# Six gelu buffers with an order of their own, and no idle matmuls in TensorE's gaps

## The chip, the cores and the metric

One Trainium2 chip; the same program runs on all 8 cores, each on 2 of the 16 images, with no traffic between cores. The metric is device microseconds of the slowest core. Engines: PE (TensorE, matmuls and transposes into PSUM), DVE (VectorE), ACT (ScalarE), POOL (GpSimd), SP (SyncE, which here only issues DMAs).

## The reference

Input x of 16 x 64 x 56 x 56, float32; two blocks, each a convolution-like mixer and a feed-forward part over tokens (pixels), with normalisations over the 64 channels (`_ln_c`, `_ln_t`).

```python
x = x + _L0_conv_ref(_ln_c(x), L0_conv_W)      # channel attention from a 64-state circuit on the mean
t = _to_tokens(x)
t = t + _L0_ffn_ref(_ln_t(t), ...)             # 8 experts, each token weighted by its top 2
x = _from_tokens(t, x)
x = x + _L1_conv_ref(_ln_c(x), ...)            # four binarised 5-tap convs, dilation 1 and 2
t = _to_tokens(x)
t = t + _L1_ffn_ref(_ln_t(t), ...)             # gelu FFN on the top half of the tokens only
x = _from_tokens(t, x)

# inside _L0_ffn_ref, for each expert
h = jax.nn.gelu(xf @ w1 + bb1, approximate=False)
y = h @ w2 + bb2
acc = acc + we[:, None] * y
# inside _L1_ffn_ref
_, idx = jax.lax.top_k(weights, k)
```

## The kernel before

Each core holds its two images as 128 partitions (2 x 64 channels) by 3136 pixels, in 7 chunks of 448 pixels. All work is cut into stages `(name, chunk, ...)`. The table `TIMETABLE` gives each stage a due time that a planner made; `order()` sorts the stages by it into the list `ORDER`, and every engine's program is a loop over `ORDER` that emits its own stages in that sequence. So the table only sets the order on each engine; nothing waits for a due time. Between engines semaphores do the waiting.

The stages that matter here, with their lines:

- `tc(l, k)` (L932, or L930 as pure transposes) turns chunk k to tokens for normalisation layer l (1 to 4) and centres it; `sq` (ACT, L802), `vsum` (DVE, L1170), `rstd` (POOL, L758, or `guess` and `newton` on ACT and DVE) and `mulT` (DVE, L1188) normalise; `back(l, k)` (PE, L940) turns it back; `evac` (ACT, L816 or L818) copies it out.
- The circuit of the channel attention (`circ_z`, `circ_vec`, PE L954 to L960) needs the sums of all 7 chunks; `x1(k)` (DVE, L1221) applies it, and layer 2 starts from `x1`.
- The gate of the experts: `glog`, `glog_turn` on PE (L973, L981), then `gate_scale` to `gate` on DVE. `cw_rows(g)` (PE, L999) turns the weights of a group of chunks (0; 1 and 2; 3 to 6), `store(g)` writes them to memory and `cast(k, q)` (SP queue) reads them back broadcast over channels, two experts at a time, into a ring of two chunks.
- An expert e of chunk k: `up(k, e)` (PE, L1009) fills a pair of PSUM banks, Z0 or Z1; `gelu(k, e)` (ACT, L878) reads it into a buffer of `G`; `down(k, e)` (PE, L1018) reads that into bank O0 or O1; `mulw(k, e)` (DVE, L1292) multiplies by the routing weights; `acc(k, e)` (POOL, L767) adds. 56 of each.
- `conv(k)` (PE, L1035) needs layer 3 of its chunk and both neighbours; then layer 4, `resid` (POOL, L773); `rlog` (PE, L1047) computes the routing numbers, `select`, `digit_count`, `decide` find the border of the top half in 8 rounds between DVE and PE, `mask...` and `out_...` apply it. The second FFN (`fup` L1009, `fgelu` L878, `fdown` L1089) fills PE in between. It shares the ring `G`.

`gelu` number n waits until the `down` of number n - `G_RING` is done:

```python
if n >= G_RING:
    old = line("gelu", "fgelu")[n - G_RING]
    full(act, *(("down", *old[1:]) if old[0] == "gelu" else ("fdown", old[1], F_HALVES - 1)))
```

The stage `idle` is a matmul on zeros whose result nobody reads. There are 23 of them in the order: 18 between the layer-1 `back`s and `tc(2, 0)`, one before `back(4, 1)`, four in the routing part and between the output steps. Five of them also wait for a stage of `IDLE_AFTER`. Eight more (`IDLE_FIRST`, L903) run at the start of the program. `HOMES` says which PSUM bank each stage uses.

Of the kernel before, what the change touches and what calls it, by code (L numbers as in the profile page):

```python
# [20 lines left out]
T = ROWS * W  # L21
CHUNKS = PIX // T
# [23 lines left out]
SQ_RING, NT_RING, G_RING, TMP_RING = 2, 3, 4, 3  # L46
# [31 lines left out]
def const_tables():  # L78
# [18 lines left out]
    for m in range(16):  # L97
# [24 lines left out]
        (0, 0): 45.71, (0, 1): 48.04, (0, 2): 49.42, (0, 3): 52.14, (0, 4): 53.29, (0, 5): 55.1, (0, 6): 56.25,  # L122
        (0, 7): 57.78, (1, 0): 60.5, (1, 1): 61.65, (1, 2): 62.8, (1, 3): 64.34, (1, 4): 65.49, (1, 5): 68.21,
        (1, 6): 69.36, (1, 7): 74.0, (2, 0): 75.11, (2, 1): 78.44, (2, 2): 79.73, (2, 3): 81.39, (2, 4): 82.54,
        (2, 5): 85.59, (2, 6): 86.74, (2, 7): 88.24, (3, 0): 92.1, (3, 1): 93.25, (3, 2): 94.58, (3, 3): 95.73,
        (3, 4): 98.45, (3, 5): 99.6, (3, 6): 100.75, (3, 7): 101.9, (4, 0): 106.97, (4, 1): 109.69, (4, 2): 110.84,
        (4, 3): 111.99, (4, 4): 113.14, (4, 5): 114.29, (4, 6): 115.5, (4, 7): 117.36, (5, 0): 118.47, (5, 1): 124.64,
        (5, 2): 125.8, (5, 3): 126.95, (5, 4): 128.1, (5, 5): 129.25, (5, 6): 130.4, (5, 7): 131.64, (6, 0): 139.97,
        (6, 1): 142.69, (6, 2): 143.84, (6, 3): 144.99, (6, 4): 146.14, (6, 5): 148.81, (6, 6): 149.96, (6, 7): 151.68,
    },  # L130
    "back": {
        (1, 0): 9.84, (1, 1): 11.67, (1, 2): 12.57, (1, 3): 14.69, (1, 4): 15.3, (1, 5): 16.53, (1, 6): 17.14,
        (2, 0): 28.3, (2, 1): 37.62, (2, 2): 47.28, (2, 3): 52.68, (2, 4): 59.09, (2, 5): 65.52, (2, 6): 69.47,
        (3, 0): 102.46, (3, 1): 123.03, (3, 2): 139.37, (3, 3): 143.45, (3, 4): 147.23, (3, 5): 151.04, (3, 6): 160.02,
        (4, 0): 156.96, (4, 1): 165.44, (4, 2): 166.91, (4, 3): 168.92, (4, 4): 170.31, (4, 5): 172.67, (4, 6): 176.0,
    },
    "border": {
        (): 201.2,
    },
    "cast": {  # L140
        (0, 1): 43.25, (0, 2): 44.85, (0, 3): 46.45, (1, 0): 54.29, (1, 1): 55.89, (1, 2): 57.49, (1, 3): 59.09,
        (2, 0): 60.69, (2, 1): 62.29, (2, 2): 63.89, (2, 3): 65.49, (3, 0): 86.11, (3, 1): 87.71, (3, 2): 89.31,
        (3, 3): 90.91, (4, 0): 92.51, (4, 1): 94.11, (4, 2): 95.71, (4, 3): 97.31, (5, 0): 98.91, (5, 1): 100.51,
        (5, 2): 102.11, (5, 3): 103.71, (6, 0): 107.99, (6, 1): 109.95, (6, 2): 113.46, (6, 3): 117.17,
    },
    "centre": {
        (2, 5): 55.56, (2, 6): 62.12, (3, 0): 92.36, (3, 1): 100.76, (3, 2): 119.47, (3, 3): 129.42, (3, 4): 135.9,
        (4, 0): 146.59, (4, 1): 157.99,
# [23 lines left out]
        (0,): 180.83, (1,): 190.83,  # L172
    },
    "columns_read": {
        (0,): 182.05, (1,): 192.74,
    },
    "conv": {
        (0,): 132.11, (1,): 149.56, (2,): 152.94, (3,): 151.58, (4,): 155.48, (5,): 163.51, (6,): 167.44,
    },
    "conv_read": {  # L180
        (0,): 133.62, (1,): 151.34, (2,): 155.28, (3,): 154.07, (4,): 156.99, (5,): 165.3, (6,): 168.95,
    },
    "cw_read": {
        (0,): 40.52, (1,): 51.56, (2,): 83.38,
    },
    "cw_rows": {
        (0,): 39.87, (1,): 50.46, (2,): 82.25,
    },
    "decide": {
        (0,): 182.84, (1,): 186.08, (2,): 188.43, (3,): 190.78, (4,): 193.34, (5,): 195.66, (6,): 198.01, (7,): 200.36,  # L190
    },
    "digit_count": {
        (0,): 182.29, (1,): 185.53, (2,): 187.88, (3,): 190.23, (4,): 192.79, (5,): 195.11, (6,): 197.46, (7,): 199.81,
    },
    "down": {
        (0, 0): 35.0, (0, 1): 43.35, (0, 2): 45.52, (0, 3): 48.76, (0, 4): 49.56, (0, 5): 53.21, (0, 6): 54.01,
        (0, 7): 55.54, (1, 0): 56.34, (1, 1): 58.19, (1, 2): 60.57, (1, 3): 62.1, (1, 4): 62.9, (1, 5): 66.05,
        (1, 6): 66.85, (1, 7): 71.81, (2, 0): 72.61, (2, 1): 75.32, (2, 2): 76.12, (2, 3): 78.83, (2, 4): 79.63,
        (2, 5): 83.7, (2, 6): 84.5, (2, 7): 86.35, (3, 0): 87.15, (3, 1): 89.0, (3, 2): 92.25, (3, 3): 93.05,
        (3, 4): 95.76, (3, 5): 96.56, (3, 6): 98.41, (3, 7): 99.21, (4, 0): 104.8, (4, 1): 105.6, (4, 2): 107.45,  # L200
        (4, 3): 108.25, (4, 4): 110.96, (4, 5): 111.76, (4, 6): 113.61, (4, 7): 115.46, (5, 0): 116.27, (5, 1): 121.33,
        (5, 2): 122.12, (5, 3): 123.56, (5, 4): 124.36, (5, 5): 127.07, (5, 6): 127.87, (5, 7): 129.4, (6, 0): 136.81,
        (6, 1): 137.61, (6, 2): 139.9, (6, 3): 141.75, (6, 4): 142.55, (6, 5): 145.47, (6, 6): 147.76, (6, 7): 148.62,
    },
    "evac": {
        (1, 0): 10.43, (1, 1): 12.51, (1, 2): 13.16, (1, 3): 15.28, (1, 4): 15.89, (1, 5): 17.12, (1, 6): 17.73,
        (2, 0): 29.15, (2, 1): 38.75, (2, 2): 48.06, (2, 3): 53.27, (2, 4): 59.68, (2, 5): 66.65, (2, 6): 70.6,
        (4, 0): 157.55, (4, 1): 166.03, (4, 2): 167.56, (4, 3): 169.51, (4, 4): 171.38, (4, 5): 173.74, (4, 6): 176.59,
    },
    "fdown": {  # L210
        (0, 0): 161.52, (0, 1): 176.53, (1, 0): 182.88, (1, 1): 184.73, (2, 0): 173.2, (2, 1): 175.05, (3, 0): 195.7,
        (3, 1): 198.05, (4, 0): 203.44, (4, 1): 204.38, (5, 0): 191.99, (5, 1): 200.4, (6, 0): 187.08, (6, 1): 189.43,
    },
    "ffn": {
        (0,): 177.48, (1,): 185.71, (2,): 176.03, (3,): 199.0, (4,): 206.96, (5,): 201.35, (6,): 190.38,
    },
    "fgelu": {
        (0, 0): 159.91, (0, 1): 175.11, (1, 0): 180.98, (1, 1): 182.44, (2, 0): 170.46, (2, 1): 172.82, (3, 0): 191.85,
        (3, 1): 195.32, (4, 0): 201.9, (4, 1): 202.82, (5, 0): 190.93, (5, 1): 194.4, (6, 0): 179.33, (6, 1): 184.79,
    },  # L220
    "fup": {
        (0, 0): 158.9, (0, 1): 174.1, (1, 0): 179.97, (1, 1): 181.43, (2, 0): 169.45, (2, 1): 171.81, (3, 0): 188.48,
        (3, 1): 194.25, (4, 0): 198.95, (4, 1): 196.6, (5, 0): 186.13, (5, 1): 193.39, (6, 0): 178.32, (6, 1): 183.78,
    },
    "gate": {
        (0,): 39.17, (1,): 47.7, (2,): 79.39,
    },
    "gate_both": {
        (0,): 37.81, (1,): 45.37, (2,): 75.9,
# [5 lines left out]
        (): 12.26,  # L235
    },
    "gate_exp": {
        (0,): 29.73, (1,): 41.46, (2,): 72.88,
    },
    "gate_first": {  # L240
        (0,): 33.92, (1,): 42.02, (2,): 70.93,
    },
    "gate_max": {
        (0,): 28.98, (1,): 40.25, (2,): 69.29,
    },
    "gate_scale": {
        (0,): 28.7, (1,): 33.07, (2,): 38.93, (3,): 37.57, (4,): 52.19, (5,): 61.16, (6,): 69.01,
    },
    "gate_second": {
        (0,): 36.87, (1,): 43.61, (2,): 74.26,  # L250
    },
    "gate_sum": {
        (0,): 38.55, (1,): 46.57, (2,): 78.1,
    },
    "gelu": {
        (0, 0): 33.94, (0, 1): 34.86, (0, 2): 36.91, (0, 3): 37.83, (0, 4): 39.19, (0, 5): 45.22, (0, 6): 46.64,
        (0, 7): 49.72, (1, 0): 50.64, (1, 1): 54.17, (1, 2): 55.09, (1, 3): 58.25, (1, 4): 60.63, (1, 5): 64.81,
        (1, 6): 65.73, (1, 7): 68.76, (2, 0): 69.68, (2, 1): 71.04, (2, 2): 71.96, (2, 3): 74.74, (2, 4): 75.66,
        (2, 5): 78.08, (2, 6): 79.0, (2, 7): 81.54, (3, 0): 82.46, (3, 1): 84.66, (3, 2): 86.41, (3, 3): 89.06,
        (3, 4): 90.91, (3, 5): 91.83, (3, 6): 94.96, (3, 7): 95.88, (4, 0): 98.47, (4, 1): 101.75, (4, 2): 102.67,  # L260
        (4, 3): 104.69, (4, 4): 106.11, (4, 5): 107.51, (4, 6): 110.16, (4, 7): 111.08, (5, 0): 113.67, (5, 1): 115.52,
        (5, 2): 118.17, (5, 3): 119.09, (5, 4): 120.53, (5, 5): 122.28, (5, 6): 126.27, (5, 7): 127.19, (6, 0): 131.34,
        (6, 1): 132.26, (6, 2): 134.6, (6, 3): 135.52, (6, 4): 139.52, (6, 5): 141.81, (6, 6): 145.14, (6, 7): 147.38,
    },
    "gelu_table": {
        (0,): 31.94, (1,): 43.72, (2,): 76.58,
    },
    "glog": {
        (0,): 24.99, (1,): 31.73,
    },  # L270
    "glog_read": {
        (0,): 27.58, (1,): 35.78,
    },
    "glog_rows": {
        (0,): 26.11, (1,): 33.44,
    },
    "glog_turn": {
        (0,): 26.83, (1,): 34.1,
    },
    "guess": {  # L280
        (1, 1): 7.78, (1, 3): 11.06, (1, 5): 14.08, (2, 0): 26.61, (2, 1): 28.95,
    },
    "idle": {
        (0,): 13.01, (1,): 13.37, (2,): 13.73, (3,): 14.09, (4,): 15.74, (5,): 17.58, (6,): 17.94, (7,): 18.3,
        (8,): 19.36, (9,): 20.4, (10,): 20.76, (11,): 21.12, (12,): 21.48, (13,): 21.84, (14,): 22.2, (15,): 22.56,
        (16,): 22.92, (17,): 23.28, (18,): 164.87, (19,): 191.43, (20,): 201.5, (21,): 201.86, (22,): 207.69,
    },
    "low": {
        (3, 0): 104.74, (3, 1): 125.72, (3, 2): 141.59, (3, 3): 145.3, (3, 4): 149.45, (3, 5): 152.78, (3, 6): 161.98,
    },  # L290
    "mask": {
        (): 203.59,
# [1154 lines left out]
```

## Time and profile before

| | us |
|---|---|
| median of 3 runs | 223.65 (222.4 to 225.43) |
| the profiled execution | 222.97 |
| its span, first to last instruction, slowest core (core 4) | 220.9 |
| spans of the 8 cores | 218.8 to 220.9 |
| PE busy in the span of core 4 | 202.3 (92%) |
| DVE, ACT, POOL busy | 154.2, 127.4, 117.3 |

The span is that of the instructions on one core; the time of the execution has a start and an end around it. Times within the trace count from the span's start. PE's ends are modelled and its matmuls overlap, so the start of one group to the start of the next is the better price of a stage that runs without a gap; "x8" is a count of matmul instructions, of which an `up`, a `down` and a `back` have 4 each and a `tc` has 8 or 4. In brackets stands the idle time of the engine before a row, and what ended it. The granted clock is 1.00 at 2.4 GHz and 0.50 at 1.2 GHz.

### The profile page before, as it was taken

The numbers are of one execution on the slowest core, as the hardware profiler recorded it, in microseconds if no ns is written. First come the engines' busy times: TensorE is split into PE (matmuls) and PEld (weight loads), VectorE is DVE, ScalarE is ACT, GpSimd is POOL, SyncE is SP. The second block draws the span as 40 slices with busy tenths as digits, with TensorE's granted clock in tenths as the row PEclk, the third lists the DMA queues.
The fourth block names the chain that finished last, engine by engine and source line by source line (L and its number), as shares of the span: only waits on it lengthen the run. The fifth ranks groups of instructions, "written<-read, shape, count | busy, mean of one in ns | idle before, by whom it ended". The sixth has DMA issues, their size and how long they took to land. (4 is left out here: it accounts for less than half of the span.)

```text
span 220.9 us, 3835 instructions; the slowest of 8 cores (218.8 to 220.9 us)
## 1 busy us (share of the span) xinstructions
PE 202.3 (92%) x1227; PEld 91.7 (42%) x1227; DVE 154.2 (70%) x369; ACT 127.4 (58%) x187; POOL 117.3 (53%) x95
## 2 busy tenths in 40 slices
PE   7977797998999999969999999999999999999890
PEld 4854462433344323323333334433665633344450
DVE  1595889997886995177565577789988522766675
ACT  2564288885636976444853754577464567343570
POOL 6560004138899455559498399397669971000043
PEclk9999999999999999999999999999999999999997
DMA  6940000063689101499999300000000000000016
GB/s 151 270 163 4 0 0 1 8 157 103 152 224 257 36 0 23 95 224 229 231 233 229 95 1 3 1 0 0 3 3 0 3 0 0 3 0 0 1 42 251
DMA packets 10547, 17.66 MB, mean 80 GB/s; under 512 B 1200, under 2 KB 10272, under 8 KB 10528
## 3 DMA queue, kind: packets, MB, share of 16 engines
q1 hardware_dynamic: 10384, 17.29, 31.5%
q8 instruction: 10, 0.16, 0.3%
q10 hardware_dynamic: 144, 0.13, 0.2%
q14 instruction: 9, 0.07, 0.1%
HBM read 15.61 MB, written 1.81 MB: 79 GB/s over the span
## 5 line engine op out<-in xcount | busy, mean ns | idle before, releaser
L767 POOL TENSOR_TENSOR x<-x,weighted 128x448 f32<-128x448 f32 x56 | 64.1, 1147 | 31.7 <-DVE weighted L1292 27.1
L878 ACT ACTIVATE gelu<-up,w_first 128x896 f32<-128x896 f32 x56 | 54.5, 1004 | 30.1 <-PE up L1009 19.0
L758 POOL TENSOR_TENSOR rstd<-var_sum,minus_half 112x8 f32<-112x8 f32 x23 | 37.7, 1645 | 30.7 <-DVE var_sum L1170 30.4
L1009 PE MATMUL up<-norm,w_first 64*128 64x448 f32 x224 | 52.9, 573 | 0.8 <-ACT gelu L878 0.4
L1018 PE MATMUL bank_O<-gelu,w_more 128*64 128x448 f32 x224 | 50.4, 555 | 2.8 <-DVE weighted L1292 2.2
L1292 DVE SCALAR_TENSOR_TENSOR weighted<-bank_O,w_first,weight_bcast 128x448 f32<-128x448 f32 x56 | 37.3, 681 | 19.2 <-PE bank_O L1018 13.3
L1009 PEld LDWEIGHTS up<-norm,w_first 64*128 64x128 f32 x224 | 18.5, 185 | 28.2 <-issue 27.4
L1170 DVE TENSOR_REDUCE var_sum<-square 112x8 f32<-112x520 f32 x28 | 19.0, 690 | 10.0 <-ACT square L802 9.5
L1018 PEld LDWEIGHTS bank_O<-gelu,w_more 128*64 128x64 f32 x224 | 13.1, 135 | 29.8 <-issue 28.6
L778 POOL TENSOR_TENSOR x<-x,x_in 128x448 f32<-128x448 f32 x3 | 4.0, 1370 | 30.0 <-DVE x_in L1378 30.0
L802 ACT ACTIVATE square<-bank_T 112x512 f32<-112x512 f32 x15 | 8.9, 595 | 19.0 <-PE bank_T L932 10.5
L878 ACT ACTIVATE gelu<-up,w_more 128x896 f32<-128x896 f32 x14 | 13.8, 1006 | 6.4 <-PE up L1009 3.3
L940 PE MATMUL bank_N<-const_early,norm_tok 112*128 112x112 f32 x100 | 14.9, 272 | 1.1 <-DVE norm_tok L1188 1.1
L940 PEld LDWEIGHTS bank_N<-const_early,norm_tok 112*128 112x128 f32 x100 | 9.9, 140 | 13.6 <-issue 9.3
L1009 PE MATMUL up<-norm,w_more 64*128 64x448 f32 x56 | 14.0, 584 | 0.0
L1089 PE MATMUL bank_O<-gelu,w_more 128*64 128x448 f32 x56 | 13.4, 562 | 0.5 <-ACT gelu L878 0.5
L1188 DVE SCALAR_TENSOR_TENSOR norm_tok<-bank_T,rstd 112x512 f32<-112x512 f32 x15 | 10.3, 688 | 3.4 <-POOL rstd L758 3.3
L818 ACT ACTIVATE norm<-bank_N 128x448 f32<-128x448 f32 x14 | 7.6, 542 | 6.7 <-PE bank_N L940 6.7
L1035 PE MATMUL bank_O<-stack,conv_stack 128*32 128x448 f16 x196 | 10.7, 357 | 0.0
L1197 DVE TENSOR_TENSOR stack<-bank_N,stack 64x448 f16<-64x448 f32 x14 | 8.7, 622 | 2.4 <-ACT stack L824 2.1
L802 ACT ACTIVATE square<-up 112x512 f32<-112x512 f32 x10 | 6.0, 598 | 7.0 <-PE up L932 7.0
L884 ACT ACTIVATE x_in<-bank_O,w_more 128x448 f32<-128x448 f32 x7 | 4.4, 629 | 9.5 <-PE bank_O L1089 9.5
(171 smaller groups left out, 249.6 us busy)
## 6 DMA issues: line engine op xcount, KB each, us to landing
weight_bcast<-cw_scratch SPq DMA_DIRECT2D x54, 224.0 KB, 6.9
x_in<-x SPq DMA_DIRECT2D x7, 224.0 KB, 6.3
out<-x SPq DMA_DIRECT2D x7, 224.0 KB, 2.1
w_more<-more SPq DMA_DIRECT2D x1, 626.5 KB, 10.2
w_first<-weights SPq DMA_DIRECT2D x1, 596.0 KB, 9.2
const_late<-late SPq DMA_DIRECT2D x1, 228.5 KB, 7.3
const_early<-early ACTq DMA_DIRECT2D x1, 128.0 KB, 3.6
cw_scratch<-cw_rows SPq DMA_DIRECT2D x1, 112.0 KB, 3.2
```

The source lines that it names most:

```text
L758: pool.tensor_tensor(RS[:, layer - 1, k, :], VS[:, layer - 1, k, :], HALF_NEG[0:TL, :], ALU.pow).then_inc(s_rs, 1)
L767: pool.tensor_tensor(chunk(X2, k), chunk(X2 if e else X1, k), TMP[:, slot(TMP_RING, "mulw", k, e), :], ALU.add).then_inc(s_acc, 1)
L802: act.activation(SQ[:, n % SQ_RING, :, 1:C + 1], flat("tc", layer, k)[0:TL, :].rearrange("p (g c) -> p g c", c=C), ACT.Square).then_inc(s_ ...
L878: act.activation(G[:, n % G_RING, :, :], Z[BANK[stage]][:, :, 0:T], func, bias=bias[:, e:e + 1]).then_inc(s_free[BANK[stage]], 1)
L940: last = pe.transpose(flat(*stage)[:, j * TL:(j + 1) * TL], NTK[:, slot(NT_RING, "mulT", layer, k), j * P:(j + 1) * P], ident[0:TL, 0:TL])
L1009: last = pe.matmul(Z[BANK[stage]][:, i, 0:T], w[h, e, :], src[h, k * T:(k + 1) * T], start=True, stop=True)
L1018: last = pe.matmul(flat(*stage)[C * i:C * i + C, 0:T], W2E[:, e, :], G[:, HIDDEN["gelu", k, e] % G_RING, i, :], start=True, stop=True)
L1035: last = pe.matmul(flat(*stage)[g:g + 2 * CO, 0:T], CWS[:, hv, n, :], S3[:, i, r0:r0 + ROWS, c0:c0 + W], start=n == 0, stop=n == len(OFFSE ...
L1089: last = pe.matmul(flat(*stage)[C * i:C * i + C, 0:T], FW2[:, h, :], G[:, HIDDEN["fgelu", k, h] % G_RING, i, :], start=h == 0, stop=h == F ...
L1170: dve.tensor_reduce(VS[:, layer - 1, k, :], SQ[:, slot(SQ_RING, "sq", layer, k), :, with_eps], AX.X, ALU.add).then_inc(s_vs, 1)
L1188: dve.scalar_tensor_tensor(NTK[:, n % NT_RING, :].rearrange("p (g c) -> p g c", c=C), flat("tc", layer, k)[0:TL, :].rearrange("p (g c) -> ...
L1292: dve.scalar_tensor_tensor(TMP[:, n % TMP_RING, :], flat("down", k, e)[:, 0:T], col["b2c"][:, e:e + 1], BCW[:, k % BCW_RING, e, :], ALU.ad ...
```

## The change

`G_RING` goes from 4 to 6, so `G` grows by two buffers. The table of due times is a new one, and with it the order of stages on all engines and the banks of `HOMES` change; no stage of the computation is added or taken away. The 23 `idle` stages leave the table, and `IDLE_AFTER` is empty; the eight at the program's start stay. Cut to its core:

```diff
-SQ_RING, NT_RING, G_RING, TMP_RING = 2, 3, 4, 3
+SQ_RING, NT_RING, G_RING, TMP_RING = 2, 3, 6, 3
...
     "conv": {
-        (0,): 132.11, (1,): 149.56, (2,): 152.94, (3,): 151.58, (4,): 155.48, (5,): 163.51, (6,): 167.44,
+        (0,): 102.23, (1,): 112.56, (2,): 152.03, (3,): 155.44, (4,): 156.8, (5,): 162.49, (6,): 163.85,
...
     "cw_rows": {
-        (0,): 39.87, (1,): 50.46, (2,): 82.25,
+        (0,): 40.88, (1,): 52.57, (2,): 79.44,
...
     "down": {
...
-        (5, 7): 129.4, (6, 0): 136.81,
-        (6, 1): 137.61, (6, 2): 139.9, (6, 3): 141.75, (6, 4): 142.55, (6, 5): 145.47, (6, 6): 147.76, (6, 7): 148.62,
...
+        (5, 2): 123.82, (5, 3): 128.36, (5, 4): 131.07, (5, 5): 133.8, (5, 6): 134.6, (5, 7): 137.31, (6, 0): 140.02,
+        (6, 1): 140.82, (6, 2): 142.78, (6, 3): 143.58, (6, 4): 146.29, (6, 5): 147.09, (6, 6): 148.94, (6, 7): 149.74,
...
     "fup": {
-        (0, 0): 158.9, (0, 1): 174.1, (1, 0): 179.97, (1, 1): 181.43, (2, 0): 169.45, (2, 1): 171.81, (3, 0): 188.48,
-        (3, 1): 194.25, (4, 0): 198.95, (4, 1): 196.6, (5, 0): 186.13, (5, 1): 193.39, (6, 0): 178.32, (6, 1): 183.78,
+        (0, 0): 147.99, (0, 1): 150.64, (1, 0): 171.93, (1, 1): 183.66, (2, 0): 181.31, (2, 1): 184.51, (3, 0): 177.84,
+        (3, 1): 186.87, (4, 0): 189.22, (4, 1): 193.92, (5, 0): 173.54, (5, 1): 174.4, (6, 0): 196.27, (6, 1): 191.57,
...
     "rstd": {
...
-        (2, 5): 58.89, (2, 6): 66.6, (3, 0): 96.84, (3, 1): 108.08, (3, 2): 123.03, (3, 3): 132.75, (3, 4): 141.08,
-        (3, 5): 138.36, (3, 6): 157.03, (4, 0): 152.89, (4, 1): 162.44, (4, 2): 160.83, (4, 3): 164.22, (4, 4): 165.83,
-        (4, 5): 169.66, (4, 6): 173.49,
...
+        (3, 5): 144.33, (3, 6): 156.38, (4, 0): 118.8, (4, 1): 137.59, (4, 2): 157.99, (4, 3): 160.89, (4, 4): 163.19,
+        (4, 5): 168.99, (4, 6): 170.6,
...
     "x1": {
-        (0,): 23.19, (1,): 22.59, (2,): 23.79, (3,): 21.99, (4,): 24.39, (5,): 24.99, (6,): 26.2,
+        (0,): 21.99, (1,): 23.79, (2,): 23.19, (3,): 22.59, (4,): 25.0, (5,): 28.24, (6,): 26.18,
...
-IDLE_AFTER = {
-    2: ("vsum", 1, 6), 3: ("vsum", 1, 5), 16: ("x1", 3), 17: ("x1", 3), 18: ("vsum", 4, 4),
-}
+IDLE_AFTER = {}
...
-    "idle": {
-        "Z0": [(0,), (1,), (2,), (3,), (4,), (5,), (6,), (7,), (8,), (9,), (10,), (11,), (12,), (13,), (14,), (15,),
-            (16,), (17,)],
-        "Z1": [(18,)],
-        "O1": [(19,), (22,)],
-        "T": [(20,), (21,)],
     },
```

The order of PE around three places, read off the two tables:

- between `cw_rows(2)` and `down(3, 2)`, before: `up(3,1)`, `down(2,5)`, `down(2,6)`, `up(3,2)`, `down(2,7)`, `down(3,0)`, `up(3,3)`, `down(3,1)`, `up(3,4)`, `up(3,5)`, `tc(3,0)`; after: `up(3,1)`, `tc(3,1)`, `back(3,0)`, `down(2,3)`, `up(3,2)`, `down(2,4)`, `down(2,5)`, `up(3,3)`, `up(3,4)`, `down(2,6)`, `down(2,7)`, `up(3,5)`, `down(3,0)`, `down(3,1)`, `up(3,6)`, `up(3,7)`, `tc(3,2)`, `back(3,1)`
- from `conv(6)` to `rlog(0)`, before: `back(4,3)`, `fup(2,0)`, `back(4,4)`, `tc(4,6)`, `fup(2,1)`, `back(4,5)`, `fdown(2,0)`, `fup(0,1)`, `fdown(2,1)`, `back(4,6)`, `fdown(0,1)`; after: `back(4,1)`, `tc(4,5)`, `back(4,2)`, `tc(4,6)`, `back(4,3)`, `back(4,4)`, `back(4,5)`, `fup(1,0)`, `back(4,6)`, `fup(5,0)`, `fup(5,1)`
- before `down(0, 2)` the new order has six stages that came after it: `back(2,2)`, `back(2,3)`, `tc(2,5)`, `up(0,7)`, `up(1,0)`, `up(1,1)`

## Rows read from the trace of the kernel before

**Rows 1.** The cores view: span and mean granted TensorE clock of a core.
```profile
core 4: 220.9 us, clock 0.993
```
**Rows 2.** Busy time by stretch, core 4: PE, PEld, DVE, ACT, POOL (instructions), clock, DMA.
```profile
25.00:30.00 5.00, 5.00 (x44) 3.97 (x45) 4.80 (x12) 3.05 (x8) 0.00 (x0) 1.00 0.00 0
...
45.00:90.00 45.00, 43.78 (x214) 15.42 (x212) 36.46 (x65) 30.22 (x39) 30.80 (x26) 1.00 0.47 117
90.00:96.00 6.00, 4.47 (x22) 1.62 (x20) 1.01 (x3) 2.91 (x3) 1.67 (x2) 1.00 0.77 160
96.00:155.00 59.00, 58.19 (x328) 21.97 (x328) 41.98 (x66) 35.05 (x44) 44.47 (x37) 1.00 0.49 110
155.00:187.00 32.00, 31.40 (x301) 16.78 (x293) 20.01 (x34) 18.28 (x30) 22.14 (x17) 1.00 0.00 1
```
**Rows 3.** Waits, core 4: who waited for whom, us in total, times, longest.
```profile
DVE weighted L1292 <- DMA weight_bcast<-cw_scratch: 5.0, 1, 5.0
ACT gelu L878 <- PE bank_O L1018: 4.0, 6, 1.4
PE bank_O L1018 <- DVE weighted L1292: 2.2, 2, 1.7
```
**Rows 4.** PE's timeline, core 4: start, us; a conv, a back, a tc; a fup.
```profile
159.71 1.55 PE L1035 MATMUL bank_O<-stack,conv_stack 128*32 128x448 f16 x28
161.20 0.60 PE L940 MATMUL bank_N<-const_early,norm_tok 112*128 112x112 f32 x4
161.64 0.60 PE L930 MATMUL bank_T<-const_early,x 128*112 128x128 f32 x4
...
178.73 1.02 PE L1009 MATMUL up<-norm,w_more 64*128 64x448 f32 x4
```
**Rows 5.** PE's timeline, core 4, at idle matmuls and behind them.
```profile
21.62 1.50 PE L948 MATMUL up<-idle_work 128*128 128x448 f16 x7
23.77 0.54 PE L948 MATMUL up<-idle_work 128*128 128x448 f16 x2 [0.65 <-DVE x L1221]
24.87 1.13 PE L932 MATMUL bank_T<-const_early,x 128*112 128x128 f32 x8 [0.56 <-DVE x L1221]
...
169.92 0.60 PE L940 MATMUL bank_N<-const_early,norm_tok 112*128 112x112 f32 x4 [0.28 <-DVE norm_tok L1188]
```
**Rows 6.** DVE's timeline, core 4: six of the seven `x1`.
```profile
22.94 3.67 DVE L1221 SCALAR_TENSOR_TENSOR x<-norm,circ_small,x_in 128x448 f32<-128x448 f32 x6
```
**Rows 7.** Busy time by stretch, core 7 (columns as in rows 2).
```profile
35.70:39.10 3.40, 3.40 (x10) 1.19 (x8) 3.16 (x19) 1.20 (x3) 2.25 (x2) 0.51 0.00 0
```
**Rows 8.** The same stretch on core 6.
```profile
35.70:39.10 3.40, 3.32 (x18) 1.42 (x16) 3.16 (x19) 2.53 (x4) 2.25 (x2) 1.00 0.00 0
```
**Rows 9.** PE's timeline on core 7; the last row is its last matmul group.
```profile
30.59 1.77 PE L1009 MATMUL up<-norm,w_first 64*128 64x448 f32 x8
...
34.55 0.51 PE L981 MATMUL bank_N<-const_early,logit_rows 96*112 96x96 f32 x4 [1.30 <-ACT logit_rows L848]
...
36.79 2.93 PE L1009 MATMUL up<-norm,w_first 64*128 64x448 f32 x8
...
213.90 0.60 PE L1100 MATMUL bank_T<-const_early,mask_wide 112*128 112x112 f32 x4
```
**Rows 10.** PE's timeline on core 6, the same places.
```profile
30.63 1.77 PE L1009 MATMUL up<-norm,w_first 64*128 64x448 f32 x8
...
36.33 1.77 PE L1009 MATMUL up<-norm,w_first 64*128 64x448 f32 x8
...
213.07 0.60 PE L1100 MATMUL bank_T<-const_early,mask_wide 112*128 112x112 f32 x4
```
**Rows 11.** PE's timeline, core 4, at the start of the program.
```profile
1.24 3.17 PE L903 MATMUL bank_O<-idle_work 128*128 128x448 f16 x8 [1.24 <-DVEq L1139]
4.35 2.05 PE L932 MATMUL bank_T<-const_early,x_in 128*112 128x128 f32 x8
6.19 2.02 PE L932 MATMUL up<-const_early,x_in 128*112 128x128 f32 x16
```

## What I expect of the change

> **What bounds the kernel now.** I read the cores view first: the slowest core needs 220.9 us at a granted clock of 0.993 [rows 1]. The profiled execution took 222.97 us, so 2.1 us lie around that span; the median of the runs shown, 223.65 us, is 0.7 us above this one execution. A change under 2%, 4.5 us, is about what a measurement here can't tell from none.
>
> Next the busy time by stretch [rows 2]: from 45 us to 187 us TensorE (PE) is idle for 1.22, 1.53, 0.81 and 0.60 us, 4.16 us of 142, and no other engine is near that. PE takes its work in program order, so the time follows from how much PE work there is, from its stalls, and from the rate at which it runs. There are three things to win or lose. (a) The stalls. The waits show that VectorE stood 5.0 us once for a DMA of the routing weights, that PE stood 2.2 us for VectorE in consequence, and that ScalarE waited 4.0 us in 6 places for a `down` to free a gelu buffer [rows 3]; that last is what two more buffers address. (b) 23 idle matmuls, which cost nothing where PE would wait anyway. (c) The clock, which they may hold up.
>
> **Six buffers and the new order.** With four buffers the `up`s run at most 6 ahead of the `down`s on PE (four buffers and two PSUM pairs); with six, at most 8; this is counted in both orders. The two orders have issued the same PE stages when `down(6,7)`, the last of the expert part, has run, but for four: the new one has done `conv(1)`, `tc(4,1)`, `back(4,0)` and `fup(0,0)` as well. By the starts of consecutive groups these take 161.20 - 159.71 = 1.49 us for a conv, 161.64 - 161.20 = 0.44 for the transposes of `back` and as much again for those of `tc(4,1)`, and 1.02 for a `fup` [rows 4]: 1.49 + 0.44 + 0.44 + 1.02 = 3.4 us. After the expert part PE has almost no idle time now (0.60 us in 32 [rows 2]), so work taken from there shortens it; but it only counts as gained where it falls into stalls before. Bounds: 0 (the expert part grows by as much) and 3.4 us (all of it in stalls).
>
> What stalls go? The 1.53 us at 90 to 96 us are the wait for weights [rows 2, 3]: `store(2)` comes behind `cw_rows(2)`, and PE has 11 stages between `cw_rows(2)` and `down(3,2)`, where it stuck; in the new order 18. Seven more stages at 0.44 to 1.02 us are 3.1 to 7.1 us more cover, more than the 1.53. The order of stores and casts on SP's queue is the same in both; only the seven `out`s change places. That stall I take as gone. Of the other 1.22 + 0.81 = 2.03 us I take 0.5 us: PE's two waits at a `down` sum to 2.2 us, of which the stall is 1.7 [rows 3]; the other 0.5 us is the one that a freer spacing of `up`s and `down`s meets, and the rest are waits at other stages. Sum: 1.53 + 0.5 = 2.0 us. The other cores have a shorter stall at that place; the slowest sets the time, and with this stall gone it comes near the others. POOL's `rstd(4,0)` and `resid(0)` move ahead of `rstd(3,4)`; POOL has room there (44.47 us busy of 59) [rows 2].
>
> The ScalarE wait of 4.0 us is not added: ScalarE is busy 35.05 us of 59 [rows 2], and PE felt it only as the short waits above. More `up`s stand ahead of the first results: before `down(0,2)` PE does six more stages, so the gate, on VectorE, has more cover; what queues behind a late gate is `mulw(0,0)` and the two PSUM banks of `down`. I take 0 for it.
>
> **The idle matmuls.** Each group of them stands before a wait. The seven at 21.62 us and the two at 23.77 us are followed by waits of 0.65 and 0.56 us for `x1`; the first of the last five by a wait of 0.28 us for VectorE before 169.92 us, whose row stands for the other four, which have such a wait behind them too [rows 5]. Without them PE waits earlier for the same thing: 0. If the last five, at 1.50/7 = 0.21 us each, were all on the path, 1.1 us would be gained; the waits exclude that. `x1(0)` moves from third to first, so `tc(2,0)` can start two `x1`s earlier, about 2 x 3.67/6 = 1.2 us [rows 6], but `glog(0)` needs four `x1`s in both orders, so I take 0 for it too.
>
> **The clock.** Between the last `back` of layer 1 and `tc(2,0)` at 24.87 us PE has little but idle matmuls [rows 5]; in the new kernel only two tiny groups of the channel-attention circuit remain there. What a lost clock does stands in this trace. On core 7 PE waited 1.30 us before 34.55 us [rows 9]; then its granted clock was 0.51 from 35.7 to 39.1 us, the lower level of the two, 1.2 GHz, while core 6 kept 1.00 [rows 7, 8]. Two `up`s took 2.93 us there and 1.77 us on core 6 [rows 9, 10]. Both cores were level before it (30.59 and 30.63 us), and their last matmul group started at 213.90 and 213.07 us [rows 9, 10]: 0.83 us at the end for 3.4 us at half rate, about half of the 1.7 us of work lost.
>
> How long will it stay low after the gap? At the program's start, the first matmul at 1.24 us, eight matmuls of `tc` take 2.05 us, and from 6.19 us sixteen take 2.02 us [rows 11]: 5 us of work until the rate doubled. Five us at half rate lose 2.5 us of work, and 25 to 30 us is a stretch where PE is busy 5.00 of 5.00 us and VectorE 4.80 [rows 2], so little hides it: upper end 2.5 us. By core 7's measure it would be 0.83 x 5/3.4 = 1.2 us at the end. The earlier `tc(2,0)` could absorb it: lower end 0. I take 1.3 us, near core 7's measure.
>
> So after the same wait core 7 lost the clock and core 6 kept it [rows 7, 8]: by core 6 there would be no cost, and the sum is 222.97 - 2.0 = 221.0 us. The Trainium skill (TensorE: Matmul & The Clock Gate, Part 1: The HAM clock gate) says that the throttled state is the default and that activity releases it; by that rule the gap is paid for and the sum is the 222.3 us below. Core 7's row agrees with it.
>
> **Sum.** 222.97 - 2.0 (stages into stalls) - 0 (idle matmuls) + 1.3 (clock at the start) = 222.3 us against the profiled execution; against the median, 0.7 us more, 223.0. I forecast 222.6, between them: no change that can be told.
>
> **The rivals.**
> *The clock price is hidden.* The `tc(2,0)` that starts 1.2 us earlier and VectorE's fillers (`steps`, `prep_conv`) cover the slow stretch, and all moved work falls into stalls: 222.97 - 3.4 = 219.6. For it: core 7 lost only half. Against: VectorE has 0.2 us of room at 25 to 30 us [rows 2].
> *The clock falls again before the routing (slower).* After `conv(6)` the new order has six `back`s, two `tc`s and one `fup` before the second `fup`; the convs and `fdown`s that fill this place now are gone, so PE waits for the layer-4 normalisation (a POOL `rstd` each). If it falls there, 3.4 us at half rate lose 1.7 us in a chain that hides none: with the full 2.5 us at the start, 222.97 - 2.0 + 2.5 + 1.7 = 225.2. It decides as soon as the two falls together cost more than the 2.0 us gained.
> *The ring was not what held PE.* The moved work lengthens the expert part by as much: 222.97 + 1.3 = 224.3. For it: the 4.0 us are ScalarE's, not PE's [rows 3].
>
> **How the numbers follow.** Forecast 0.55, hidden price 0.17, second fall 0.20, ring without effect 0.08. Range: from the hidden price, 219.6, to the second fall with some of the median's offset, 225.2 + 0.4 = 225.6; what is left out, about 2 in 10, lies in the outer halves of those two. Faster by over 2% means below 219.2: half of the hidden price's chance and little else, 0.10. Slower by over 2% means above 228.1: a second fall with the stage gain gone (222.97 + 2.5 + 1.7 = 227.2) and something more, 0.06. Within 2%: 0.84.
>
> **What would show it.** Granted clock 0.5 in a stretch from about 23 to 29 us on every core; VectorE's wait for `weight_bcast` of chunk 3 gone and PE idle under 0.3 us there; the last expert `down` at most 1.5 us later than now; the conv-to-`rlog` stretch about 3 us shorter. It would be wrong if the clock held, if it fell in more than one place, or if a DMA wait came elsewhere, where the casts of chunk 6 come behind later `down`s of chunk 4.

## The result, and the profile after

The changed kernel takes 228.19 us (median of 4 runs, 227.92 to 228.64) against 223.09 (222.40 to 225.43) before: a ratio of 1.024, 95% interval 1.021 to 1.027. It is slower, and the forecast of 222.6 and its range, up to 225.6, were both too low. The profiled execution took 228.64 us, of which 1.8 lie around the span of the slowest core, core 1. Two executions of the experiments below, one of run 1 and one with nine idle matmuls in the gap, took 253 us in a slow state, with the cores of one die at a mean clock of 0.80 to 0.88, and no median here counts them.

The view of the changed kernel that answers to [rows 1], the spans of its cores:

```profile
core 0: 225.0 us, clock 0.947
core 1: 226.8 us, clock 0.948
...
core 6: 225.0 us, clock 0.953
core 7: 221.0 us, clock 0.973
```

All cores are longer and all have a lower mean clock. Where it is low, the page of the changed kernel shows in tenths, for 40 equal slices of core 1's span (5.67 us each):

```profile
PEclk9985599799999999999999999999999969999997
```

There are three dips: at 16 to 29 us, at 40 and at 183. (Line numbers after the change are 15 lower than before.) Busy time by stretch of core 1, set on these dips, and then core 4, on the stretches of [rows 2]; columns as there, the last three being granted clock, DMA share and GB/s:

```profile
15.80:29.30 13.50, 8.75 (x42) 5.97 (x42) 7.42 (x21) 3.94 (x13) 1.58 (x2) 0.50 0.01 2
29.40:39.60 10.20, 8.03 (x60) 5.12 (x58) 9.44 (x42) 9.02 (x16) 0.55 (x1) 1.00 0.00 1
39.60:43.00 3.40, 3.40 (x12) 1.43 (x13) 3.02 (x13) 1.44 (x2) 2.69 (x2) 0.50 0.00 0
...
183.00:186.30 3.30, 3.30 (x10) 1.42 (x12) 0.69 (x1) 1.91 (x3) 3.30 (x4) 0.50 0.00 0
...
45.00:90.00 45.00, 41.45 (x211) 15.95 (x209) 37.78 (x72) 30.89 (x41) 28.36 (x23) 1.00 0.49 115
90.00:96.00 6.00, 6.00 (x30) 2.07 (x30) 5.41 (x9) 4.59 (x6) 3.28 (x3) 1.00 0.45 114
96.00:155.00 59.00, 57.87 (x330) 22.14 (x326) 40.01 (x62) 33.87 (x42) 44.11 (x38) 1.00 0.54 116
```

Two things stand here. At 0.50 TensorE (PE) ran at 1.2 GHz for 13.5 us at the start, in place of the 5 us or so of the prediction, and again at 39.6 and 183 us. And PE's stall at 90 to 96 us is gone (6.00 of 6.00 busy; 4.47 in [rows 2]), but at 45 to 90 us it is now idle for 3.55 us where it was 1.22, and at 96 to 155 us for 1.13 where it was 0.81: together 4.7 us against the 3.6 of [rows 2].

PE's timeline on core 1 (start, duration, line, tile, count, and in brackets the idle time before and what ended it):

```profile
15.80 0.98 PE L925 MATMUL bank_N<-const_early,norm_tok 112*128 112x112 f32 x4 [0.89 <-ACT gate_centred L826]
17.59 0.98 PE L925 MATMUL bank_N<-const_early,norm_tok 112*128 112x112 f32 x4 [0.81 <-ACT norm L801]
...
22.34 0.19 PE L939 MATMUL bank_N<-circ_small,const_late 128*16 128x1 f32 x2 [1.23 <-DVE circ_small L1191]
...
25.78 2.05 PE L917 MATMUL bank_T<-const_early,x 128*112 128x128 f32 x8 [1.99 <-DVE x L1206]
...
180.20 0.57 PE L925 MATMUL bank_N<-const_early,norm_tok 112*128 112x112 f32 x4 [0.79 <-ACT norm L803]
182.28 0.60 PE L925 MATMUL bank_N<-const_early,norm_tok 112*128 112x112 f32 x4 [1.51 <-DVE norm_tok L1173]
182.82 1.80 PE L994 MATMUL up<-norm,w_more 64*128 64x448 f32 x4
```

The clock fell among the last `back`s of layer 1 (a `back` takes 0.98 us from 15.80 on, 0.60 in [rows 4]), so ahead of the gap in which the prediction looked for it, and it lasted through the circuit, `tc(2,0)` and `glog(0)`. And it fell before the routing, after two waits between the last `back`s, 0.79 us for ScalarE's `evac` (L803) and 1.51 us for VectorE's `mulT` (L1173): a `fup` of four matmuls takes 1.80 us there, 1.02 in [rows 4]. By the clock records of all cores: each has a first spell from 15.7 to 17.8 us on, 10.2 us long on cores 2, 4 and 7 and 13.7 on the others; cores 1, 2 and 4 a second of 3.4 us at 37 to 40; and all but core 7 one at 180 to 183, of 3.4 us on cores 1 and 2 and of 6.8 on the other five. Core 7, with the first alone, has the shortest span.

Of the waits of [rows 3], after (core 1):

```profile
ACT gelu L863 <- PE bank_O L1003: 3.4, 6, 0.9
...
PE up L994 <- ACT gelu L863: 1.7, 2, 1.0
...
PE bank_O L1003 <- DVE weighted L1277: 1.5, 4, 0.5
```

The wait of VectorE (DVE) for a DMA of weights is gone; ScalarE still waits for `down`s, 3.4 us where it was 4.0, six buffers or not; and PE now waits 1.7 us for ScalarE's gelus to empty its banks.

### The profile page after: what moved, and what is told of

Same layout as the page of the kernel before. It is cut to its first block, busy times and chain, and to the rows that moved or that the text cites. A ratio compares the mean times of both kernels' runs of the same rounds, so it can differ in the third digit from the quotient of the medians.

```text
span 226.8 us, 3782 instructions; the slowest of 8 cores (221.0 to 226.8 us)
## 1 busy us (share of the span) xinstructions
PE 201.1 (89%) x1204; PEld 93.9 (41%) x1204; DVE 154.4 (68%) x369; ACT 128.1 (56%) x187; POOL 117.0 (52%) x95
## 4 chain that ended last, share of the span: by engine, by line
PE 53%; DVE 17%; POOL 13%; issue 6%; DMA 4%; ACT 2%; SPq 2%; DVEq 0%; POOLq 0%
PE up L994 17%; PE bank_O L1003 11%; POOL x L752 10%; PE bank_O L1074 5%; PE bank_N L925 5%; DMA w_first<-weights 4%; DVE weighted L1277 4%; PE bank_O L1020 3%; POOL rstd L743 3%; PE bank_T L917 2%; PE bank_T L915 2%; PE up L917 1%; PE bank_N L1049 1%; DVE var_sum L1155 1%; PE bank_N L1047 1%
## 5 line engine op out<-in xcount | busy, mean ns | idle before, releaser
L994 PE MATMUL up<-norm,w_first 64*128 64x448 f32 x224 | 53.9, 583 | 2.1 <-ACT gelu L863 1.7
L1003 PE MATMUL bank_O<-gelu,w_more 128*64 128x448 f32 x224 | 49.8, 554 | 2.2 <-DVE weighted L1277 1.5
L1003 PEld LDWEIGHTS bank_O<-gelu,w_more 128*64 128x64 f32 x224 | 13.5, 135 | 29.4 <-issue 28.1
L925 PE MATMUL bank_N<-const_early,norm_tok 112*128 112x112 f32 x100 | 16.3, 292 | 4.1 <-DVE norm_tok L1173 1.5
L787 ACT ACTIVATE square<-bank_T 112x512 f32<-112x512 f32 x17 | 10.1, 596 | 13.4 <-PE bank_T L917 12.7
L925 PEld LDWEIGHTS bank_N<-const_early,norm_tok 112*128 112x128 f32 x100 | 11.7, 156 | 10.6 <-issue 7.2
L994 PE MATMUL up<-norm,w_more 64*128 64x448 f32 x56 | 15.0, 624 | 0.0
L1173 DVE SCALAR_TENSOR_TENSOR norm_tok<-bank_T,rstd 112x512 f32<-112x512 f32 x17 | 11.7, 687 | 3.0 <-POOL rstd L743 2.9
L1074 PE MATMUL bank_O<-gelu,w_more 128*64 128x448 f32 x56 | 13.2, 561 | 0.0
L803 ACT ACTIVATE norm<-bank_N 128x448 f32<-128x448 f32 x14 | 7.6, 542 | 6.9 <-PE bank_N L925 6.9
L1148 DVE TENSOR_REDUCE mean<-bank_T 112x8 f32<-112x512 f32 x9 | 6.2, 689 | 6.1 <-PE bank_T L915 6.1
L917 PE MATMUL bank_T<-const_early,x 128*112 128x128 f32 x48 | 7.5, 306 | 2.3 <-DVE x L1206 2.0
L809 ACT ACTIVATE stack<-bank_N 64x448 f16<-64x448 f32 x14 | 7.5, 535 | 3.0 <-PE bank_N L925 2.9
```

The lines of the kernel that those rows point to most:

```text
L917: last = pe.matmul(to, src, col["center"], start=True, stop=True)
L925: last = pe.transpose(flat(*stage)[:, j * TL:(j + 1) * TL], NTK[:, slot(NT_RING, "mulT", layer, k), j * P:(j + 1) * P], ident[0:TL, 0:TL])
L994: last = pe.matmul(Z[BANK[stage]][:, i, 0:T], w[h, e, :], src[h, k * T:(k + 1) * T], start=True, stop=True)
L1003: last = pe.matmul(flat(*stage)[C * i:C * i + C, 0:T], W2E[:, e, :], G[:, HIDDEN["gelu", k, e] % G_RING, i, :], start=True, stop=True)
L1074: last = pe.matmul(flat(*stage)[C * i:C * i + C, 0:T], FW2[:, h, :], G[:, HIDDEN["fgelu", k, h] % G_RING, i, :], start=h == 0, stop=h == F ...
L1173: dve.scalar_tensor_tensor(NTK[:, n % NT_RING, :].rearrange("p (g c) -> p g c", c=C), flat("tc", layer, k)[0:TL, :].rearrange("p (g c) -> ...
```

## The experiments

Two theories at first. **Clock**: the idle matmuls held it at two places, and its loss is the whole of the loss. **Order**: the new order is itself slower. In the profiled runs I compare spans as well as times, because a spell shows on the core that has it. The slowest core's span is, as a median over the runs, 220.8 us before and 226.4 after. The idle stages put back are matmuls of the same form as those of before.

**1. Early idle matmuls back.** The 18 of the first group, in the new order:

```diff
+    "idle": {
+        (0,): 13.02, (1,): 13.37, (2,): 13.73, (3,): 14.09, (4,): 15.74, ... (16,): 22.6, (17,): 22.64,
+    },
-IDLE_AFTER = {}
+IDLE_AFTER = {2: ('vsum', 1, 6), 3: ('vsum', 1, 5)}
```

> The changed kernel with 18 idle matmuls put back ahead of tc(2,0), none later. Clock theory: the loss is the half-rate spells, so the spell from about 16 to 29 us goes, the one at 180 to 187 us stays, and the time falls from 228.2 by 2.5 to 3.5 us to about 225. Rival, the new order itself is slow (its first mulw comes later): the time stays within 1 us of 228.2 although the clock is back.

**2. Idle matmuls ahead of the last `back`s**, 11 of them, none early:

```diff
+        (18,): 169.01, (19,): 169.02, (20,): 169.03, (21,): 171.01, ... (27,): 171.07, (28,): 172.9,
```

> The changed kernel with 11 idle matmuls in the waits between back(4,3) and back(4,6), none earlier. Clock theory: the spell at 180 to 187 us goes, the first stays, about 3 us less than 228.2, so about 225. Rival, the order is slow: within 1 us of 228.2. Second rival, the waits there are too long for 11 idle matmuls: the spell stays, at 228.

**3. Both groups.**

> Both sets put back: six buffers and the new order with the clock kept up. Clock theory: the undisturbed part of core 7 of the changed kernel had a span of 221.0 with only the first spell, some 2.5 us of it, so a span near 218.5 and a time of 220 to 221, 1% below the kernel before. Rival, the order is slow: 225 or more with a granted clock of 0.99.

Measured against 222.68 us before: 228.01 us, ratio 1.023 (1.017 to 1.029), with the early ones; 226.50, 1.018 (1.013 to 1.023), with the late ones; 225.42, 1.011 (1.007 to 1.015), with both. The medians of the slowest span say it better: 226.4 after, 225.0, 224.65, and 222.75 with both, so 1.4 and 1.75 us less one by one and 3.65 less together. Run 1's time hides its gain, as 2.8 to 3.0 us lie outside its slowest span. The early ones took the first spell from most cores, the late ones the third from all; the page of run 2 shows the clock of its slowest core, with the dip at 183 us gone and the first one left:

```profile
PEclk9985599799999999999999999999999999999999
```

Cores of run 1 and, below, of run 3:

```profile
core 6: 219.5 us, clock 0.996
core 7: 225.0 us, clock 0.969
```

```profile
core 0: 219.6 us, clock 0.998
...
core 5: 221.9 us, clock 0.989
core 6: 220.1 us, clock 0.996
```

In run 1 core 6 had no spell before 217 us and took 219.5 us; core 7, with spells at 16.3, 36.8 and 180.1 us, took 225.0. So the clock theory carries most of the loss, but its numbers missed: I had 225 for each single group and 220 to 221 for both, and 225.42 leaves 2.7 us. Some 0.8 to 1.0 of these do not lie in the span: outside it lie 2.8 us in run 3 and 1.8 before and after. As medians, the five kernels of the new order with all 18 early ones have 2.7 to 3.0 us there and the others 1.8 to 2.0; no row shows what that is. 1.95 us are in the slowest span, and there five of eight cores still had a spell of 3.4 us, at 15 or at 35 us.

**4. The idle matmuls alone.** The order before, four buffers, the 23 `idle` stages taken out of the table:

> The kernel before, four buffers and the old order, without its 23 idle matmuls. Clock theory: it loses the first spell, 2.5 to 3.5 us, and nothing in the routing part, where the old order keeps TensorE full: 225.5 to 226.5. Rival, the idle matmuls matter only together with the new order: 223.1, no change.

225.93 us, ratio 1.016 (1.010 to 1.021); slowest span 224.15, 3.35 us more than before. The number is the expected one. Its page:

```profile
PEclk9995569999999999999999999999999999999978
```

In the old order there is no dip at 180 us; `fup`s and `fdown`s of the second FFN lie between the last `back`s there. But the loss is not that at the start alone. Cores 2, 5 and 7 have one more spell of 3.4 us at 211 to 212 us, in the output steps, where PE waits 0.79 us for `route_hit` and the two idle matmuls that stood before that wait are gone. These three are the slowest, 223.7 to 223.8 us; the others took 221.1 to 222.7, so the first spell alone costs 1.2 to 2.8 us over the 219.9 of an undisturbed core. That the time came out as expected is in part luck. The fall before the routing comes with the new order; whether the one idle matmul that stood before `back(4,1)` would have held it was not tried.

**5. Where the first spell is lost.** Run 1's group split: nine among the `back`s, or nine in the gap ahead of `tc(2,0)`.

```diff
+        (0,): 13.02, (1,): 13.37, (2,): 13.73, (3,): 14.09, (4,): 15.74, (5,): 17.58, (6,): 17.94, (7,): 18.3, (8,): 19.36,
```

> The new order with only the nine idle matmuls among the layer-1 backs, none in the gap ahead of tc(2,0) and none later. If the clock falls because of the waits among the backs, it holds through to 35 us and the time is that of the run with 18, 228.0. If it falls in the gap, a spell starts at 20 to 24 us and lasts 7 to 10 us, and the time is 228 to 229.

```diff
+        (9,): 20.4, (10,): 20.76, (11,): 21.12, (12,): 21.48, (13,): 21.84, (14,): 22.2, (15,): 22.56, (16,): 22.6, (17,): 22.64,
```

> The new order with only the nine idle matmuls in the gap ahead of tc(2,0). The run with only the other nine still had a spell of 3.4 us at 15 to 16 us on five cores and one at 23 to 26 us on all. If those among the backs matter only for the spell at 15 us, this run has a spell of 3.4 to 7 us from 15 to 18 us on every core and none from 22 to 30 us; if the clock, once lost among the backs, stays low until x1, the spell is 10 us or more, as without any.

229.15 us, ratio 1.030 (1.025 to 1.035), and 230.31 us, 1.035 (1.032 to 1.039): each half is no better than none. The pages' rows, first the nine among the `back`s, then the nine in the gap:

```profile
PEclk9997889999999999999999999999999959999999
```

```profile
PEclk9985599599999999999999999999999979999998
```

With the first nine the clock held through the `back`s (but for 3.4 us at 15 to 16 us on six cores) and fell in the gap on every core, at 23 to 27 us, for 3.4 or 6.8 us. With the second nine it fell at 15 to 19 us and stayed low for 6.8 to 13.7 us: on two cores, 2 and 7, it was back when `tc(2,0)` started, on the others the idle matmuls in the gap did not bring it back in time. At half rate they stand in its way, as `vsum(2,0)` starts at up to 29.5 us where it was at most 28.5 without any. Both groups are needed; one spell comes from the one stretch if not from the other.

**6. What is left in run 3.** There `back(1,2)` still waits 0.89 us for ScalarE with the idles behind it. Two are moved ahead of it:

```diff
-        (0,): 13.02, (1,): 13.37,
+        (0,): 12.9, (1,): 12.95,
```

> The new order with all idle matmuls of the run with both groups, two of them moved in front of back(1,2), where PE waits 0.89 us for ScalarE and where four cores then lost the clock at 15 us. If what is left of the loss (225.4 against 222.7) is clock alone, the spell at 15 us goes, only the one at 35 us on one or two cores stays, and the time is 223 to 224, with undisturbed cores at spans of 219.5 to 220.3. If the order itself costs, the time stays at 224.5 to 225.5.

225.31 us, 1.012 (1.007 to 1.016), so no change in the time. The spell at 15 us went from four cores to one, but five had one at 35 us:

```profile
core 0: 219.6 us, clock 0.996
...
core 5: 220.1 us, clock 0.998
core 6: 222.5 us, clock 0.987
```

It comes behind PE's wait for `logit_rows`, which lasts until ScalarE is through two table loads, 1.3 us before and 1.7 in the new order; whether the longer wait is what makes this spell more frequent was not tried. Over the profiled runs of the new order with both groups (run 3, this one and that of the spread order in section 7) 15 of 24 cores had one spell of 3.4 us (ten at 35 us, five at 15), with a mean span of 221.65 us; the nine without lie between 219.6 and 220.4, mean 220.1. In the profile before, seven cores have none, mean 219.9. So on a core whose clock holds, the new order with these idle matmuls is 0.2 us longer in the mean, which is within the scatter of the cores (218.8 to 220.9 before), and not 2.0 shorter; the rest of the span is clock.

**7. Why the order gains nothing.** Core 6, whose clock holds in both profiles to the end of the expert part. Busy time by stretch, before the change:

```profile
46.00:60.00 14.00, 13.46 (x68) 4.82 (x68) 12.25 (x21) 8.52 (x13) 10.11 (x9) 1.00 0.59 145
60.00:70.00 10.00, 10.00 (x54) 3.82 (x52) 7.51 (x13) 5.24 (x7) 9.33 (x9) 1.00 0.93 213
70.00:84.00 14.00, 13.44 (x66) 4.67 (x62) 13.41 (x28) 11.34 (x14) 7.11 (x6) 1.00 0.26 57
84.00:100.00 16.00, 15.75 (x78) 5.52 (x76) 8.11 (x14) 9.52 (x11) 11.07 (x10) 1.00 0.68 153
100.00:130.00 30.00, 29.79 (x146) 10.55 (x144) 18.82 (x30) 18.41 (x22) 21.89 (x19) 1.00 0.71 169
```

and in run 3:

```profile
46.00:60.00 14.00, 12.57 (x66) 4.76 (x64) 10.97 (x23) 9.34 (x13) 8.06 (x7) 1.00 0.40 102
60.00:70.00 10.00, 9.77 (x50) 3.78 (x48) 8.41 (x13) 6.94 (x8) 7.69 (x7) 1.00 0.81 196
70.00:84.00 14.00, 12.31 (x62) 4.46 (x60) 13.51 (x25) 8.82 (x12) 7.73 (x7) 1.00 0.57 124
84.00:100.00 16.00, 15.78 (x84) 6.25 (x82) 11.45 (x20) 10.86 (x14) 12.21 (x11) 1.00 0.59 138
100.00:130.00 30.00, 29.20 (x184) 10.71 (x182) 21.91 (x35) 16.11 (x21) 21.06 (x18) 1.00 0.79 164
```

PE is idle for 0.54 + 0.00 + 0.56 + 0.25 + 0.21 = 1.6 us before and for 1.43 + 0.23 + 1.69 + 0.22 + 0.80 = 4.4 us in run 3. It is so on every core: 4.2 to 4.4 us in run 3, 1.1 to 3.0 before. And at 84 to 100 us core 6 had no stall to fill: the 1.53 us of [rows 2] belonged to core 4, and the others stood 0.08 to 0.60 us at 90 to 96 us. The first of the new stalls, in the timeline of run 3, core 6:

```profile
45.84 1.28 ACT L870 ACT_TABLE_LOAD   x1
47.13 1.91 ACT L870 ACTIVATE gelu<-up,w_first 128x896 f32<-128x896 f32 x2
48.93 0.55 ACT L850 ACTIVATE weight_bcast<-bank_N 128x448 f32<-128x448 f32 x1
...
49.62 1.28 DVE L1284 SCALAR_TENSOR_TENSOR weighted<-bank_O,w_first,weight_bcast 128x448 f32<-128x448 f32 x2 [1.66 <-ACT weight_bcast L850]
...
48.39 1.92 PE L1001 MATMUL up<-norm,w_first 64*128 64x448 f32 x8 [0.98 <-ACT gelu L870]
```

The new table has `spread(1)` ahead of `spread(0)` and the read of the latter behind two gelus and a table load: the weights of expert 0 are the last to come, and the first `mulw` starts at 49.4 us at the earliest core (44.5 before). Whether that is the cause was tried by mending it:

```diff
     "gate_exp":    (1,): 42.05 -> 46.3
     "spread":      (0,): 44.96 -> 42.18,  (1,): 42.18 -> 43.9
     "spread_read": (0,): 46.15 -> 43.81,  (1,): 43.81 -> 44.6
```

> The same, and in addition spread(0) ahead of spread(1) with their reads ahead of gelu(0,7), and gate_exp(1), which brings the table loads, behind gelu(0,7). Theory that the order lost its gain at the first experts: VectorE's wait of 1.66 us for weight_bcast ahead of mulw(0,0) and PE's wait of 0.98 us for a gelu at 48 us go; mulw(6,7) and the end come 1.0 to 2.0 us earlier than in the run without this edit. Rival, that the later stalls take it back: under 0.4 us at the end.

225.25 us, 1.011 (1.006 to 1.016), against 225.31: nothing at the end. On core 6 the first two `mulw` start at 47.99 us, 1.6 earlier, and PE's idle time at 46 to 60 us falls from 1.43 to 1.05 us, but the third `mulw` comes at 51.93 where it was 52.26, since its `down` stands behind `tc(2,5)` and `back(2,3)` on PE. The rival was right: the later stalls set the pace.

**8. The ring alone.** The old order with six buffers:

```diff
-SQ_RING, NT_RING, G_RING, TMP_RING = 2, 3, 4, 3
+SQ_RING, NT_RING, G_RING, TMP_RING = 2, 3, 6, 3
```

> The order before with six gelu buffers in place of four, nothing else. By the prediction's reading ScalarE's 4.0 us of waits for a down go, but PE felt them in under 0.5 us: no change, 222.2 to 222.9. If the ring is what holds PE, 220 to 221.5.

222.36 us against 222.64, ratio 0.998 (0.996 to 1.001): no difference that can be told. ScalarE's waits for a `down` (3.5 to 4.1 us on each core before) are gone from all eight cores there, so they held nothing up. The new order with four buffers was not tried: its `up`s run eight ahead of the `down`s, and four buffers and two pairs of banks hold six.

**9. Three of the moved stages back.** On the kernel of section 6, `conv(1)`, `fup(0,0)` and `tc(4,1)` behind `down(6,7)`:

```diff
     "conv":  (1,): 112.56 -> 150.7       "conv_read": (1,): 114.07 -> 151.6
     "tc":    (4, 1): 132.83 -> 153.0     "mulT":      (4, 1): 139.25 -> 159.0
     "fup":   (0, 0): 147.99 -> 150.62    "fgelu":     (0, 0): 149.0 -> 151.0
```

(with `centre`, `sq`, `vsum` and `rstd` of `(4, 1)`, and other banks for `tc(4,1)` and `fup(0,0)`).

> The run with both groups of idles and the front wait filled, and three of the four moved stages put back behind down(6,7), as before the change: conv(1), fup(0,0) and tc(4,1), with what hangs on them (1.49 + 1.02 + 0.44 = 2.95 us of PE work). If the moved work fills stalls of the expert part, as the prediction had it, mulw(6,7) comes less than 1 us earlier and the end 2 to 3 us later. If it only lengthens the expert part, mulw(6,7) comes 2.5 to 3.0 us earlier and the end stays within 0.5 us.

227.52 us, ratio 1.021 (1.020 to 1.023). The earliest core starts `mulw(6,7)` 2.25 us earlier (154.56 against 156.81) and ends 2.5 later (222.1 against 219.6). Each expectation is half right. The moved work lengthens the expert part by 2.25 of its 2.95 us, so only 0.7 us of it fell into stalls. But put back it costs 4.7 us in the tail, as a new wait comes there (core 0):

```profile
167.23 1.13 PE L924 MATMUL up<-const_early,x 128*112 128x128 f32 x8 [1.71 <-DVE x L1289]
```

VectorE's read of a conv comes late there and layer 4 with it. Where I put the stages is part of that price, so this says that the early place is right for this order, not that it gains against the old one.

## Why the prediction was wrong

Two terms of the sum failed: the 2.0 us for stages into stalls, of which at most 0.8 came, and the 1.3 us for the clock, where three spells cost about 6 us on the slowest core.

**Six buffers and the new order: failed, the 2.0 us did not come.** The mechanism named did happen: the wait for the weights of chunk 3 is gone and PE is idle 0.00 us at 90 to 96 us. The step that failed is "That stall I take as gone", used as a gain for the whole kernel, and "I take 0 for it" for the later first results. The stall was core 4's; core 6 took 219.5 us without it, so at best the slowest core (220.9) would have come to the mean of the undisturbed cores, 219.9. It came to 220.1 where the clock holds: at most 0.8 us for the slowest core, none for the others. Behind it stand 2.8 us of new stalls on core 6 (4.4 - 1.6), from the late first weights to the gate of chunks 1 and 2. `mulw(6,7)` comes 4.0 us later at the earliest core of run 3 than before (156.77 against 152.80), where at most 1.5 was named; as a mean of the cores whose clock holds it is 3.4 us (156.9 against 153.5). From there to the last `resid` the new order is 2.0 us shorter (24.98 us against 26.94), where about 3 was named for the stretch from the convs to `rlog`, and after it another 1.4 us in the mean (38.1 against 39.5): what the tail gave, the expert part took. Which of the new stalls took it stays open: only the first was mended, and that gained nothing at the end (section 7). The rival "the ring was not what held PE" (0.08) is what the order's own part came to.

**The ring: right.** Alone it takes ScalarE's waits for a `down` away and changes nothing in the time. In the new order they are back with six buffers (3.4 us after, 4.0 in [rows 3]).

**The idle matmuls: right as work as far as known, wrong as a place.** No run gains by their removal; their own time can't be parted from the clock's, as every core of run 4 has a spell. But they stood among the `back`s too, and the prediction looked only at the gap behind them.

**The clock at the start: right in kind, mis-sized.** 1.3 us were taken (bound 2.5), for some 5 us at half rate from 23 us on. It was 10.2 to 13.7 us from 16 us on, and in the old order the first spell alone cost 1.2 to 2.8 us of span (run 4). The step that failed is the place where it starts: here it fell after waits of 0.8 and 0.9 us between stages of 0.6 us, and what comes after, the circuit's tiny groups between waits of 1.2 and 2.0 us, did not end it. The cores of run 2 with a spell of 13.7 us and no other took 223.0 to 223.3 us, 3 us over an undisturbed one; core 7 after, with 10.2 us, 0.9 us over. PE was busy for 8.75 of the 13.5 us on core 1, so half rate lost some 4.4 us of work, and 3 us is two thirds of it. "Core 7's measure", half of the lost work, was low for the short spells too: in section 6 one of 3.4 us costs 1.6 us in the mean, where 1.7 us of work are lost.

The clock came back on core 1 at 29.4 us, after `tc(2,0)` and `glog(0)` had run without a wait between them. The Trainium skill (TensorE: Matmul & The Clock Gate, Part 1: The HAM clock gate) has the throttled state as the default that activity releases; the trace agrees. The rival by which this price is hidden (0.17) is out: the spell cost 0.9 us at the least and 3 us on the cores of run 2.

**The second fall before the routing: the rival that came.** It had 0.20 and 225.2 us. Its place was as named, and of the two waits there the longer (1.51 us) is for the layer-4 normalisation; the other (0.79 us) is for an `evac`. That it is these waits is borne out by run 2, where idle matmuls in them took the spell from every core. Its price had been put at 1.7 us; from the start of the last `resid` to that of `ffn(1)` it took 11.9 us on core 7 without a spell, 13.3 on core 1 with 3.4 us and 14.8 on core 0 with 6.8: 1.5 and 2.9 us, nearly all the work lost, as said, but the spell was mostly of the longer kind. The forecast itself had put it at nothing, and its chance was too low: the list of stages between `conv(6)` and `rlog` had already shown that PE is left with chains there.

**A third kind was not foreseen:** 3.4 us at 35 to 40 us, on 3 of 8 cores after, the one that core 7 had before [rows 7, 8].

Added up on core 1, the slowest: the prediction's sum without what lies around it is a span of 220.9 - 2.0 + 1.3 = 220.2 us, and 226.8 came, 6.6 us more. The order gave 0.8 in place of 2.0: 1.2. The first spell cost 3 in place of 1.3: 1.7. The spell at 39.6 us, by the 221.65 against 220.1 us of section 6: 1.6. That at 183 us: 1.5. These make 6.0; 0.6 us stay without a name. The prices come from other cores and runs: added up for the other cores of this profile, they miss the span by up to 1.1 us.

No run of these beats the kernel before by more than can be told; the ring alone is the nearest.

## What to carry to other kernels

Work that does nothing can hold a clock up for what comes after: before it is taken out, look at each wait around it, also those of under a microsecond between short stages, and price the spell from a core that has one and a core that has not. A stall seen on the slowest core is a gain only down to the next core, so the same stretch has to be read on an undisturbed one. And an order that moves work out of the tail is paid for where it goes to, unless the stalls there are counted one by one.

## What was not expected of the hardware

Half of the idle matmuls was no better than none (229.15 and 230.31 us against 228.19), though each half removed or shortened a spell on some cores. With the first nine the mean span of all cores fell, from 225.0 to 224.5 us, and the median of the slowest rose, from 226.4 to 227.35: eight cores run the same program, and the slowest sets the time. With the second nine the mean rose too, to 225.9; at half rate they took 3.54 us ahead of `tc(2,0)` on core 0, where it was 1.88 in run 3.

VectorE's small operations on the gate differ threefold in duration. In run 3, core 6, the same 112x256 operation with two inputs from SBUF (mean ns of one is the second number behind the bar):

```profile
L1259 DVE TENSOR_TENSOR gate_sel<-gate_sel 112x256 f32<-112x256 f32 x1 | 1.2, 1245 | 0.0
...
L1250 DVE TENSOR_TENSOR gate_sel<-gate_sel,gate_small 112x256 f32<-112x256 f32 x1 | 0.8, 787 | 0.0
...
L1254 DVE TENSOR_TENSOR gate_sel<-logits,gate_small 112x256 f32<-112x256 f32 x1 | 0.4, 426 | 0.0
```

The first runs at 78.58 us, beside GpSimd's adds of `acc`, which the timeline has from 77.13 for 2.42 us and from 80.63; the last at 75.44, where GpSimd is idle. Five such operations were lengthened there, three in the profile before, on a VectorE that is busy 13.5 of 14 us (13.4 before). The Trainium skill (SBUF — State Buffer, Who interferes with whom) says that the two engines share a port pair under an exclusive lock and that a VectorE instruction with two SBUF inputs contends there; these rows agree. That this is what makes the new order's stalls at 70 to 84 us was not tried.
